# A chain of four convolutional layers on one core: the first 3x3 convolution's products laid out over eight array tiles instead of four

## The edit

conv1's output is cut into quarters instead of vertical strips: 7 row pairs (`BG`) times 56 columns (`BX`), again 392 columns a product. For each of the three taps `kx`, four lane groups `q` and two row halves `h` stand in a row, so that eight positions of the array occur. Row half `h` computes the left or the right column half according to `q`, and the right column half of the stream (`X1`, `XB`) lives two lane groups further (`swapped`); no two products of a round have the same bank and lane group. For one `h`, lane groups 0 and 1 go to one bank and 2 and 3 to the other; the other `h` has them the other way round.

What follows from the new place of the right half: `normalise_stream` is eight instructions of half the width; `move_stream` is one copy of the left half and two of 64 partitions of the right half, back to the old places; `wproj` is laid out accordingly by the host; the host also supplies `xs`, the stream already laid out, and `load_xb` is one DMA in runs of 6272 bytes. `add_conv1` adds quarters and takes the statistics of the upper half of `X1` after the first two additions, of the lower half after the other two.

```diff
 QN = QG * QX
 BG = QG // 2
 BX = W // 2
+def swapped(strip, half):
+    return (strip + 2 * half) % NQ
 def cell_outs(col, row):
...
 W_ALL = _n
-def conv_block(nc, x, wqkv, wproj, bproj, rel_bias, w1, wc, bc, w3, sw3, b3, g_all, ident, out):
+def conv_block(nc, x, xs, wqkv, wproj, bproj, rel_bias, w1, wc, bc, w3, sw3, b3, g_all, ident, out):
     ctx = ExitStack()
     with ctx:
         def sb(name, shape, dt=FP32):
...
             def load_xb(i):
                 if not (isinstance(i, int) and i == 0):
                     sp.wait_ge(added1, i * NQ)
-                for q in range(NQ):
-                    for r in range(2):
-                        at = 32 * q + 16 * r
-                        sp.dma_start(XB[at:at + 16], x[i].rearrange("c (q g r) w -> q r c g w", q=NQ, r=2)[q, r]
-                                     ).then_inc(xb_in, 16)
+                sp.dma_start(XB[:].rearrange("p g w -> p (g w)"), xs[i]).then_inc(xb_in, 16)
             def send_pair(key):
                 T, own, s = P[key[1]], 32 * key[2], halo[key]
...
                 else:
                     pe.wait_ge(added1, i * NQ + 1)
                 pe.sem_inc(pe_held, 1)
-                a, b = 2 * half, 2 * half + 1
-                for xs in ((a, b), (b, a)):
-                    for kx in range(3):
-                        for s in range(NQ):
-                            at = slice(64 * (s // 2), 64 * (s // 2) + 64)
-                            xq = xs[s // 2]
-                            rhs = S[INPUT[1]][at, QG * (s % 2):QG * (s % 2 + 1), QX * xq + kx:QX * (xq + 1) + kx]
-                            done = nc.tensor.matmul(side_ps[32 * s:32 * s + 32, xq % 3, 0:QN],
+                for kx in range(3):
+                    for q in range(NQ):
+                        for h in range(2):
+                            at = slice(64 * h, 64 * h + 64)
+                            xh = int(q // 2 != h)
+                            top = QG * (swapped(q, xh) % 2) + BG * half
+                            rhs = S[INPUT[1]][at, top:top + BG, BX * xh + kx:BX * (xh + 1) + kx]
+                            done = nc.tensor.matmul(side_ps[32 * q:32 * q + 32, (2 * half + xh) % 3, 0:QN],
                                                     w_c1[at, 32 * kx:32 * kx + 32], rhs, start=kx == 0, stop=kx == 2)
                 done.then_inc(conv1_done, 1)
...
                     dve.sem_inc(held, 1)
                     dve.wait_ge(conv_done, last_read)
                 for q in range(NQ):
-                    at = slice(32 * q, 32 * q + 32)
                     h, lo = q // 2, QG * (q % 2)
-                    nc.vector.tensor_scalar(S[INPUT[1]][64 * h:64 * h + 32, lo:lo + QG, 1:W + 1], X[at], nm[at, 2:3],
-                                            nm[at, 3:4], ALU.mult, ALU.add).then_inc(c_ready, 1)
+                    for xh in range(2):
+                        cols = slice(BX * xh, BX * (xh + 1))
+                        at = slice(32 * swapped(q, xh), 32 * swapped(q, xh) + 32)
+                        done = nc.vector.tensor_scalar(
+                            S[INPUT[1]][64 * h:64 * h + 32, lo:lo + QG, 1 + BX * xh:1 + BX * (xh + 1)], X[at, :, cols],
+                            nm[at, 2:3], nm[at, 3:4], ALU.mult, ALU.add)
+                    done.then_inc(c_ready, 1)
             def empty(m, cells):
...
                 dve.wait_ge(proj_done, i * WROWS + k + 1)
                 if k == 0:
                     dve.sem_inc(held, 1)
-                    dve.wait_ge(xb_in, (i + 1) * N_LOAD * 16)
+                    dve.wait_ge(xb_in, (i + 1) * 16)
                 rows = XB[:].rearrange("p g w -> p (g w)")[:, k * CHUNK:(k + 1) * CHUNK]
                 nc.vector.scalar_tensor_tensor(rows, proj_ps, bp_sb[:, 0:1], rows, ALU.add, ALU.add
                                                ).then_inc(x1_ready, 1)
...
             def add_conv1(i):
                 second.start(i)
-                for xq in range(NQ):
-                    dve.wait_ge(conv1_done, i * 2 + xq // 2 + 1)
-                    cols = slice(QX * xq, QX * (xq + 1))
-                    src = side_ps[:, xq % 3, 0:QN].rearrange("p (g j) -> p g j", j=QX)
-                    nc.vector.tensor_tensor(X1[:, :, cols], src, XB[:, :, cols], ALU.add).then_inc(added1, 1)
-                dve.wait_ge(added1, (i + 1) * NQ)
-                stream_stats(second, X1, st2)
+                rows1 = X1[:].rearrange("p g w -> p (g w)")
+                for t in range(NQ):
+                    dve.wait_ge(conv1_done, i * 2 + t // 2 + 1)
+                    at = (slice(None), slice(BG * (t // 2), BG * (t // 2 + 1)), slice(BX * (t % 2), BX * (t % 2 + 1)))
+                    src = side_ps[:, t % 3, 0:QN].rearrange("p (g j) -> p g j", j=BX)
+                    nc.vector.tensor_tensor(X1[at], src, XB[at], ALU.add).then_inc(added1, 1)
+                    if t % 2:
+                        dve.wait_ge(added1, i * NQ + t + 1)
+                        for c in (t - 1, t):
+                            second.inc(nc.vector.bn_stats(st2[:, c, :], rows1[:, c * QN:(c + 1) * QN]))
                 second.hold()
                 nc.vector.bn_aggr(mv2[:], st2[:].rearrange("p c k -> p (c k)")
                                   ).then_inc(norm_sems[2]["meanvar_ready"], 1)
...
                 if not (isinstance(i, int) and i == 0):
                     dve.wait_ge(x3_stored, i * 16)
-                nc.vector.tensor_copy(X2[:], X1[:]).then_inc(moved, 1)
+                nc.vector.tensor_copy(X2[:, :, 0:BX], X1[:, :, 0:BX])
+                for h in range(2):
+                    done = nc.vector.tensor_copy(X2[64 * h:64 * h + 64, :, BX:W], X1[64 - 64 * h:128 - 64 * h, :, BX:W])
+                done.then_inc(moved, 1)
             def body(m):
                 early, late = isinstance(m, int) and m < 0, isinstance(m, int) and m >= B - 2
...
+def _streams(x):
+    nat = x.reshape(B, CH, NQ, QG, 2, W).transpose(0, 2, 4, 1, 3, 5)
+    return np.concatenate([np.stack([nat[:, swapped(q, h)] for q in range(NQ)], 1)[..., BX * h:BX * (h + 1)]
+                           for h in range(2)], -1).reshape(B, 128, QG * W)
 def _stationary(w, out, chans, kx, kind):
     lhs = np.zeros((128, 32), w.dtype)
...
         for o in range(3):
             wqkv[s, o, s] = a["L0_conv_w_qkv"][o * CH:(o + 1) * CH].T
         for r in range(2):
-            at = 32 * (k % NQ) + 16 * r
+            at = 32 * swapped(k % NQ, k // NQ) + 16 * r
             wproj[s, k // NQ, r, at:at + CH] = a["L0_conv_w_proj"].T
     grid = np.stack(np.meshgrid(np.arange(PW), np.arange(PW), indexing="ij")).reshape(2, -1)
     idx = grid[:, :, None] - grid[:, None, :] + (PW - 1)
...
     same = (group[:, None] == group[None, :]).astype(f)
     g_all = np.tile(same, (BLK, BLK)) / (2 * BLK)
     return {
-        "x": x, "wqkv": wqkv, "wproj": wproj, "bproj": np.tile(a["L0_conv_b_proj"], BLK)[:, None],
+        "x": x, "xs": _streams(x), "wqkv": wqkv, "wproj": wproj, "bproj": np.tile(a["L0_conv_b_proj"], BLK)[:, None],
         "rel_bias": rel, "w1": w1s, "wc": wc, "bc": bc, "w3": w3.reshape(128, -1),
         "sw3": np.tile(a["L3_conv_scale_weight"], 8)[:, None], "b3": np.tile(a["L3_conv_bias"], 8)[:, None],
         "g_all": g_all.astype(f),
```

## The program it belongs to

```
x = x + window_attention(gn(x))      # L0: 4x4 windows, 16 heads of size 1, 1x1 projections
x = x + conv3x3(gn(x), w1)           # L1: 16 -> 16 channels ("the first convolution", conv1)
x = x + cells(gn(x))                 # L2: a 4x4 grid of 3x3-convolution cells with ReLU
x = x + quantised_conv3x3(gn(x))     # L3: int8-like, needs one maximum over all images
```

## Where the time went without the edit

| what | us or share |
|---|---|
| runs: lowest, median, highest | 3264.89, 3272.43, 3275.43 |
| the profiled execution | 3265.59 |
| its span, first to last instruction | 3263.8 |
| PE busy (matmul) | 2815.6, 86% |
| DVE busy | 2303.8, 71% |
| ACT busy | 2013.4, 62% |
| mean granted clock of TensorE | 0.95 |
| data DMA queue, share of 16 engines | 60.5% |

### Its profile

One profiled execution on the slowest core, in us unless ns is written; L12 is line 12 of the kernel. 1 busy time (PEld: TensorE's weight loads), 2 busy tenths in 40 slices (PEclk: granted clock), 3 DMA queues, 4 the chain that ended last, 5 costly groups with the idle time before them and its releaser, 6 DMA issues.

```text
span 3263.8 us, 86927 instructions
## 1 busy us (share of the span) xinstructions
PE 2815.6 (86%) x39132; PEld 1191.0 (36%) x39132; DVE 2303.8 (71%) x1977; ACT 2013.4 (62%) x2317; POOL 23.3 (1%) x67
## 2 busy tenths in 40 slices
PE   3655699989999899989998999989998989899934
PEld 2552233333333333333333333333333333333312
DVE  7977993989678995899588876889589940420224
ACT  1103976767758675766767775767676666767413
POOL 0000000000000000000000000000000000000000
PEclk9776999999999999999999999999999999999977
DMA  3003666577756766587656776586757555866566
GB/s 60 10 0 50 85 76 80 78 93 101 90 77 85 105 80 87 71 112 84 85 72 90 100 90 81 76 115 71 99 72 110 76 76 71 105 95 80 71 124 119
DMA packets 95700, 269.67 MB, mean 83 GB/s; under 512 B 79824, under 2 KB 80592, under 8 KB 83408
## 3 DMA queue, kind: packets, MB, share of 16 engines
q1 hardware_dynamic: 95312, 263.86, 60.5%
HBM read 23.01 MB, written 12.85 MB: 11 GB/s over the span
## 4 chain that ended last, share of the span: by engine, by line
PE 67%; DVE 14%; ACT 9%; issue 7%; SPq 1%; DMA 1%; POOL 0%; DVEq 0%; ACTq 0%; POOLq 0%
PE conv_banks L815 41%; PE conv_banks L829 18%; ACT pair L674 4%; ACT half L674 3%; DVE half L1003 2%; PE side_banks L742 2%; PE side_banks L776 2%; DVE pair L1003 1%; DVE score_max L1092 1%; PE stat_bank L786 1%; ACT scores L660 1%; PE conv_banks L904 1%; DVE pair L1089 1%; DVE scores L1018 1%; DVE score_max L1045 1%
## 5 line engine op out<-in xcount | busy, mean ns | idle before, releaser
L815 PE MATMUL conv_banks<-pair,w_cells 128*32 128x392 f32 x17664 | 1542.4, 498 | 46.6 <-issue 34.2
L674 ACT ACTIVATE pair<-conv_banks,b_cells 32x784 f32<-32x784 f32 x1316 | 1213.9, 922 | 597.3 <-PE conv_banks L829 531.1
L829 PE MATMUL conv_banks<-half,w_cells 64*32 64x392 f32 x18432 | 875.8, 507 | 142.2 <-ACT pair L674 64.4
L815 PEld LDWEIGHTS conv_banks<-pair,w_cells 128*32 128x32 f32 x17664 | 551.1, 109 | 981.0 <-issue 922.4
L674 ACT ACTIVATE half<-conv_banks,b_cells 32x392 f32<-32x392 f32 (+1 forms) x780 | 521.0, 668 | 204.3 <-PE conv_banks L829 128.3
L829 PEld LDWEIGHTS conv_banks<-half,w_cells 64*32 64x32 f32 x18432 | 337.4, 107 | 661.8 <-issue 609.8
L1003 DVE TENSOR_SCALAR half<-conv_banks,b_cells 32x392 f32<-32x392 f32 (+1 forms) x180 | 114.4, 636 | 333.0 <-PE conv_banks L829 174.2
L1003 DVE TENSOR_SCALAR pair<-conv_banks,b_cells 32x784 f32<-32x784 f32 x220 | 227.5, 1034 | 103.5 <-PE conv_banks L829 93.3
L1016 DVE TENSOR_TENSOR scores<-qkv 128x1792 f32<-128x1792 f32 x98 | 198.0, 2020 | 112.0 <-ACT qkv L655 111.8
L660 ACT ACTIVATE scores<-scores 128x1792 f32<-128x1792 f32 x104 | 176.8, 1700 | 93.6 <-DVE scores L1094 57.4
L1026 DVE TENSOR_REDUCE score_max<-scores 128x112 f32<-128x1792 f32 x98 | 198.0, 2020 | 9.5
(11 more groups left out here) (93 smaller groups left out, 1129.7 us busy)
## 6 DMA issues: line engine op xcount, KB each, us to landing
pair<-pair SPq DMA_DIRECT2D x384, 391.9 KB, 8.6
half<-half SPq DMA_DIRECT2D x352, 192.4 KB, 5.4
x_block<-in_x SPq DMA_DIRECT2D x64, 98.0 KB, 5.4
stream<-in_x SPq DMA_DIRECT2D x64, 98.0 KB, 4.9
x_scratch<-stream SPq DMA_DIRECT2D x8, 784.0 KB, 7.6
pair<-x_scratch SPq DMA_DIRECT2D x8, 784.0 KB, 16.0
out_dram<-pair SPq DMA_DIRECT2D x32, 196.0 KB, 4.3
half<-half SPq DMA_DIRECT2D x176, 7.1 KB, 4.6
```

What stands on the lines that cost most here:

```text
L674: done = nc.scalar.activation(dst, src, ACT.Relu, bias=b_ap)
L815: done = nc.tensor.matmul(conv_ps[32 * q:32 * q + 32, n + b, 0:QN], w, P[row][:, QG * s + BG * (q // 2):QG * s + BG * (q // 2 + 1), BX * ( ...
L829: done = nc.tensor.matmul(conv_ps[32 * q:32 * q + 32, n + h, 0:QN], w_all[rows, at:at + 32], T[rows, QG * u + BG * (q // 2):QG * u + BG * ...
```

## Measured

The edit saved 1.3% of the run time.

The changed kernel took 3228.95 us (4 runs, 3228.08 to 3229.92) against 3270.2 (4 runs, 3264.89 to 3275.43): ratio 0.9874, 95% interval 0.9856 to 0.9892. Its profiled execution took 3229.92, with a span of 3228.1 against 3263.8: 35.7 us less, where the forecast's sum said 33.9. In a later measurement the medians were 3228.35 and 3267.79.

What follows compares the result with a forecast made beforehand. PE holds 67% of the chain of waits, so conv1's savings count nearly whole. Terms 18.7 + 3.9 + 3.9 + 4.4 + 1.0 - 2.2 - 1.0 + 5.2 = 33.9 us gave 3231.7 or 3238.5; named 3235, range 3222 to 3253.

Steps and rivals of the forecast that it cites:

- conv1 on PE: conv1's products with eight array positions in a row: 2.15 us a half instead of 4.01, 18.7 us in images 2 to 6.
- the term of 1.87: Gain in us per conv1 half at full clock, counted for 10 halves in images 2 to 6.
- Image 0's half 0: conv1's first half of image 0, at the low clock: about 3.93 us instead of 6.49, a gain of 2.56.
- images 1 and 7: conv1 there: low clock ends at about the same time regardless, so 2.0 + 1.87 = 3.9 us gained in each.
- Rival (a): conv1's row halves hold each other up in a bank: 3266 us if four wide (chance 0.05), 3298 if slower (0.04).
- normalise_stream: Eight half-width DVE instructions of 681 ns: +1.1 us a call, costing 2.2 in image 0 and 1.0 in images 2 to 6.
- rival (b): The narrower DVE instructions cost as much as the wide ones (1088 ns): 3259 us; chance 0.05.
- load_xb: One DMA for eight shortens PE's instruction-fetch stall at the loop's jumps: 1.3 us a jump, 5.2 over four.
- rival (c): Stall at the jumps shrinks at its upper bound and the clock falls less: 3222 to 3226 us; chance 0.12.
- Statistics: In image 0 the upper half's two statistics move ahead of half 1: 1.0 us gained between half 1 and the norm.
- move_stream: One DVE copy becomes three of half the width: +0.5 to +1.9 us an image, hidden in DVE's 6.36 us idle.
- DVE's slack: DVE's idle time, 7.05 us before its first shared cell, covers the 2.4 us it is later after the jump.

Runs made afterwards that it cites:

- two_parts: The changed kernel with conv1's products in the old order of positions, four positions first, then the other four, in the new layout: 3235.13 us.
- before_late_input: The kernel before with the input's halo sent before unit 1 of the next step, after the jump, instead of before unit 67: 3278.27 us, ratio 1.0030.
- conv_twice: The changed kernel with every group of conv1's products computed twice over, output unchanged: 3259.3 us, +31.0.
- late_input: The changed kernel with the input's halo sent before unit 1 of the next step, after the jump, instead of before unit 67: 3219.46 us.

## Afterwards

### Why the prediction was right

**conv1 on PE.** The mechanism and nearly the size: 1.99 us a half instead of 2.15, 2.02 gained, so 20.2 us in images 2 to 6 where 18.7 stood. The row that gave 2.15 was of a unit behind a 128x32 unit, and conv1 stands behind a unit of its own tile size. The timelines show what the neighbour does: from its start to the next start, a unit of L829 takes 2.16 us ahead of a 128x32 unit and 2.02 ahead of conv1, in both kernels. So the term of 1.87 was 0.15 too small: a unit and conv1's half together take 6.17 us before and 4.14 after. Image 0's half 0 fell by 2.3 us (2.56 forecast) and half 1 by 2.0. For images 1 and 7 the premise that the low clock ends at the same time whatever PE does was too simple: half 0 fell by 2.6 us in image 1, and by only 1.5 in image 7, all of whose half 0 now lies at the low clock (0.50). That the time is on the path is shown by PE's own balance, 30.9 us less busy time of 35.7, and by the unit behind each half, which starts without a gap in both kernels. conv1's own rows lost 32.7 us; by the stretches without a jump somewhat less of it reached the end, 3.0 to 3.7 us of 4.0.

**Rival (a)** is out, by 1.99 us a half and by the two_parts run. The rule of the Trainium skill (TensorEngine Tiling (Array Packing), Restrictions and Gotchas) would have the two row halves not use a bank at once; here they do, in different lane groups, at full pace. The measurement decides: 1.99 us, and a round of 0.34.

**normalise_stream.** 680 ns an instruction, forecast 681; rival (b) is out. The place where it would cost was read rightly and the cost was zero, not 1.0: SP's queue absorbed the 1.1 us. But the step's sign is in doubt: alone, in the kernel before, the same instructions made it 6 us faster. No run shows why. That they shift the input's halos against PE's instruction packets was the guess, and before_late_input, which shifts them further, went the other way; this stays open.

**load_xb.** 3.8 and 4.9 us off the waits in two profiles, 5.2 forecast. The size came out partly by luck, through errors that offset each other: the first wait shrank by 1.8, 0.4, 2.1 and 1.8 us at the four jumps instead of 1.3 at each, and the second, which I had left alone, fell by 0.4 and 0.1 at the first two and grew by 1.5 and 1.4 at the others, to about 3. With the clock the jumps gained 4.9 us in the first profile and 4.2 in the second, so what rival (c) said of the clock came true only in part: it fell less behind the first wait and more behind the second. In time the load is worth 4.8 us in the changed kernel; alone, in the kernel before, it gave 6, which its trace does not explain.

**Statistics, move_stream, DVE's slack** came out as forecast by the trace: copies of 563 ns, idle times that kept 5.45 and 7.02 us. PE's wait between half 1 and the norm's first product in image 0 fell from 3.94 to 2.67 us, 1.3 for the 1.0 forecast from the earlier statistics; they have no run of their own.

**What was off.** Image 7 to the end gave 2.1 of 3.9 us. Half 0 and half 1 there gave 3.5; the remaining 1.4 us went somewhere in 590 us and no run was spent on them. Image 6 to 7 gave 1.0 less than its two halves, image 0 to 1 about 1 more than its halves, statistics and normalisation; both are open. Between the medians the gain is 41.3 us (39.4 in the later measurement), 4 to 6 more than between the profiles, because the execution profiled before was among its fast ones, as the forecast had allowed for by half.

### What to carry to other kernels

Compare a slow group of products with another of the same shape in the same trace, and with the same kind of unit behind it: here both had one tile size and one column count, the difference was how many array positions the layout let occur, and it was the gain, because the chain ran through the group. A layout that costs DVE a few narrow instructions can be paid from idle time; look for the row in which that idle time stands. At a loop's jump, look at what stands in the DMA queues from the jump to the second wait; here it paid to have transfers past both. Price a stall there up to where the clock is full again, not by its waits alone. When a test kernel changes more than the one thing, as conv_twice did at its jumps, compare a stretch that holds only that thing.

### What the runs showed of the hardware

- The array's positions run with a lag of their own: with twelve products for four positions ahead of twelve for the other four, the second group starts two rounds after the first, 2.69 to 2.70 us for 24 products against 1.99 interleaved and 4.01 where only four positions occur.
- Two row halves write different lane groups of one bank at a time without a longer round (0.34 us).
- At the jump PE waits twice: before its first record, 5.4 to 5.5 us before and 3.9 to 5.5 in all four kernels with the short-run load just ahead, 3.2 to 5.0 with the new load, and again after 17 records, 0.4 to 3.3 (at one jump of late_input not at all). In conv_twice, whose loop holds more PE instructions, it waited once, 2.8 to 2.9 us, and ran 96 records on.
- A wait at the jump costs more than itself: behind 5.5 us the granted clock is 0.50 and 17 records take 3.47 us instead of 1.83; behind a second wait of 3.1 us it is 0.54 and 79 records take 8.5 us instead of 6.86.
- 48 records of 64x32 products, eight side by side, take 2.02 us from their start to the next start ahead of products of the same tile size, and 2.16 ahead of 128x32 ones (before, around image 2's conv1).
